# Attention, second norm and output by channels from the second pair on, in a fused attention and feed-forward kernel

### Which function is being tuned?

```python
def layernorm(x):                       # over the 512 channels
    return (x - mean(x)) / sqrt(var(x) + 1e-5)

def wkv(time_decay, time_first, k, v):  # a scan over tokens, state aa, bb, pp
    w, u = -exp(time_decay), time_first
    def step(carry, kv_t):
        aa, bb, pp = carry; kt, vt = kv_t
        ww = u + kt
        q = maximum(pp, ww)
        e1, e2 = exp(pp - q), exp(ww - q)
        y_t = (e1 * aa + e2 * vt) / (e1 * bb + e2)
        ww2 = pp + w
        q2 = maximum(ww2, kt)
        e1b, e2b = exp(ww2 - q2), exp(kt - q2)
        return (e1b * aa + e2b * vt, e1b * bb + e2b, q2), y_t
    ...

def ffn(x1):
    w_up = dequant4bit(w_up_q, w_up_scale).T      # (q - 7.5) * scale
    x2 = relu(x1 @ w_up + b_up + x1 @ w_up_lora_a @ w_up_lora_b)
    w_down = dequant4bit(w_down_q, w_down_scale).T
    return x2 @ w_down + b_down + x2 @ w_down_lora_a @ w_down_lora_b

x = x + wkv(time_decay, time_first, layernorm(x), ctx)
x = x + ffn(layernorm(x))
```

### What was edited?

For the whole pairs x is loaded a second time with channels on the partitions. The row of scales and shifts of the first norm is stored to DRAM and read back to all partitions (`spread`). The exponential, the attention, the residual, the second norm and the output then stay by channels. The second norm's sums over channels are matmuls with a matrix of 1/512 (`mean`, `variance`); its inverse root is found from Ln and Exp and one Newton step. `down` is turned around: the weights are stationary, for the half pairs too, and the hidden values move. All transposes of whole pairs go. The output is stored by channels.

```diff
+            def load_stats(q):
+                for j in range(JT):
+                    sp.dma_start(mix[:, j, :], xs[q, j]).then_inc(x_mix[j], 16)
+
+            def load_channels(q, par, c):
+                sp.dma_start(x_of(par)[:, c, :], xc[q, c]).then_inc(x_ch[c], 16)
+
+            def spread(q):
+
+                w = q - 1
+                sp.wait_ge(ln1_done, q + 2)
+                sp.dma_start(stat_row[q, 0], ln_row[:]).then_inc(row_out, 16)
+                sp.wait_ge(row_out, 16 * w + 16)
+                sp.dma_start(bc[:].rearrange("p w t -> p (w t)"),
+                             scratch[q].broadcast_to([P, 2 * PAIR])).then_inc(bc_in, 16)
...
+            sp.wait_ge(wt_done, 2 * HT)
+            spread(1)
...
+            def pair(p, par):
+                u = p + 1
+                sp.wait_ge(nlo_done, KT * u + KT)
+                load_stats(p + 1)
+                load_v(u + 1, ALL, 0)
+                load_v(u + 1, ALL, 1)
+                for c in range(KT):
+                    store(p - 1, 1 - par, c)
+                for c in range(KT):
+                    sp.wait_ge(stored[c], 16 * p)
+                    load_channels(p + 1, 1 - par, c)
+                spread(p + 1)
+                load_v(u + 1, ALL, 2)
+                load_v(u + 1, ALL, 3)
...
+            def normal(u, par, c):   # c 0, 1 on VectorE, 2, 3 on GpSimd
...
+                nc.vector.tensor_tensor(mix[:, c, :], x_of(par)[:, c, :], bc[:, 0, :], ALU.mult).then_inc(zd_step, 1)
+                dve.wait_ge(zd_step, 2 * w + c + 1)
+                nc.vector.tensor_tensor(mix[:, c, :], mix[:, c, :], bc[:, 1, :], ALU.add).then_inc(zd_done, 1)
...
+            def second_norm(u, par):
+                add_x1(u, par, 1)
+                add_x1(u, par, 2)
+                x1(u, par, 3)
+                add_x1(u, par, 3)
+                sum_low(u)
+                for c in range(KT):
+                    deviate(u, par, c)
+                add_squares(u)
+                square_low(u)
+                root(u)
+                for c in range(KT):
+                    scale(u, c)
...
+            def root_seed(u):
...
+                nc.scalar.activation(kv[:], turn[1][:], ACT.Ln, bias=eps[:, 0:1]).then_inc(seed_step, 1)
+                act.wait_ge(seed_step, 3 * w + 1)
+                nc.scalar.activation(kva[:], kv[:], ACT.Exp, scale=-0.5).then_inc(seed_step, 1)
+                act.wait_ge(seed_step, 3 * w + 2)
+                nc.scalar.activation(past[:], kva[:], ACT.Square).then_inc(seed_step, 1)
...
-                    nc.tensor.matmul(acc[t][:], hi, dn_hi[:, i, :], start=(i == 0), stop=False)
-                    nc.tensor.matmul(acc[t][:], hi, dn_lo[:, i, :], start=False, stop=False)
-                    last = nc.tensor.matmul(acc[t][:], lo, dn_hi[:, i, :], start=False, stop=(i == HT - 1))
...
+                    nc.tensor.matmul(bank, dn_hi[:, i, cut], hi, start=begins, stop=False, skip_group_check=js != ALL)
+                    nc.tensor.matmul(bank, dn_lo[:, i, cut], hi, start=False, stop=False, skip_group_check=js != ALL)
+                    last = nc.tensor.matmul(bank, dn_hi[:, i, cut], lo, start=False, stop=(i == HT - 1),
+                                            skip_group_check=js != ALL)
...
+            def mean(u):
+                pe.wait_ge(slo_done, 2 * (u - 2) + 1)
+                nc.tensor.matmul(turn[0][:], ones[:], sum_hi[:], start=True, stop=False)
+                nc.tensor.matmul(turn[0][:], ones[:], sum_lo[:], start=False, stop=True).then_inc(mean_done, 1)
+
+            def variance(u):
+                pe.wait_ge(slo_done, 2 * (u - 2) + 2)
+                nc.tensor.matmul(turn[1][:], ones[:], sum_hi[:], start=True, stop=False)
+                nc.tensor.matmul(turn[1][:], ones[:], sum_lo[:], start=False, stop=True).then_inc(vari_done, 1)
...
+            for i in range(HT):
+                up(1, SECOND, i)
+                if i < 2:
+                    down(0, FIRST, HT - 2 + i)
+                else:
+                    down(1, SECOND, i - 2)
+                if i == 14:
+                    pe.wait_ge(ones_done, 1)
                     pe.wait_ge(nlo_done, 2 * KT)
...
+                    mean(2)
+            down(1, SECOND, HT - 2)
             down(1, SECOND, HT - 1)
+            variance(2)
 
             def pair(p, is_last):
                 u = p + 1
                 for i in range(HT):
...
                     up(u, ALL, i)
...
+                    if not is_last and i == 12:
+                        pe.wait_ge(dev_done, KT * p)
+                        mean(u + 1)
+                    if not is_last and i == 14:
+                        pe.wait_ge(newton_done, 2 * p)
+                        variance(u + 1)
                     if i >= 2:
                         down(u, ALL, i - 2)
```

More of the change, by code:

```diff
@@ L59, in outputs_before, with h_columns, relu_columns, build @@
 def outputs_before(u, js):
-    return (JT - 1) * (u - 1) - 1 if js == ALL else u
+    return (KT - 1) * u
 def slot(js, i):
-    return i % 3 if js == ALL else i % 2
+    return i % 2 if js == FIRST else i % 3
+def h_columns(js, i):
+    if js == FIRST:
+        return slice(i // 2 % 2 * HALF, i // 2 % 2 * HALF + HALF)
+    return columns(js)
+def relu_columns(js, i):
+    return slice(0, PAIR) if js == ALL else slice(i % 2 * HALF, i % 2 * HALF + HALF)
 def downs_before_hidden(u, js, i):
-    if js != ALL:
-        return HT * u + i - 1
+    if js == FIRST:
+        return max(i - 3, 0)
+    if js == SECOND and i < 3:
+        return (HT - 1, HT, 0)[i]
     return HT * u + max(i - 2, 0)
-def build(nc, x, ctx_t, decay, first, q_up, q_dn, w_scales, b_up, b_dn, lora_rows, lora_cols, out):
+def build(nc, x, x_t, ctx_t, decay, first, q_up, q_dn, w_scales, b_up, b_dn, lora_rows, lora_cols, scratch, out):
     xt = x.rearrange("(n j p) d -> n j p d", p=P, j=JT)
-    ot = out.rearrange("(n j p) d -> n j p d", p=P, j=JT)
+    xs = x.rearrange("(n p j) d -> n j p d", p=P, j=JT)
+    xc = x_t.rearrange("(c p) (n t) -> n c p t", p=P, t=PAIR)
     vt = ctx_t.rearrange("(c p) (n t) -> n c p t", p=P, t=PAIR)
+    ot = out.rearrange("(c p) (n t) -> n c p t", p=P, t=PAIR)
+    stat_row = scratch.rearrange("n o (w p j) -> n o p w j", p=P, j=JT)
     with ExitStack() as ctx:
@@ L165, in build, with x_of, acc_of @@
         y1 = [psum("y1_0"), psum("y1_1")]
-        acc = [psum(f"acc{t}") for t in range(JT)]
+        acc = [psum(f"acc{t}") for t in range(KT)]
+        def x_of(par):
+            return x_odd if par else x_even
+        def acc_of(js, t):
+            if js == ALL:
+                return acc[t][:]
+            return acc[js[0] + t // 2][:, t % 2 * HALF:t % 2 * HALF + HALF]
         par_in = sem("par_in")
@@ L178, in build @@
         x_in = [sem(f"x_in{j}") for j in range(JT)]
+        x_ch = [sem(f"x_ch{c}") for c in range(KT)]
+        row_out = sem("row_out")
+        bc_in = sem("bc_in")
         v_in = [sem(f"v_in{s}") for s in range(2)]
@@ L221, in build @@
         ln2_done = sem("ln2_done")
+        xc_done = sem("xc_done")
+        add_done = sem("add_done")
+        shi_done = sem("shi_done")
+        slo_done = sem("slo_done")
+        mean_done = sem("mean_done")
+        dev_done = sem("dev_done")
+        sq_done = sem("sq_done")
+        vari_done = sem("vari_done")
+        seed_step = sem("seed_step")
+        newton_done = sem("newton_done")
         n_done = sem("n_done")
@@ L311, in _ @@
             load_v(1, SECOND, 3)
-            for n in range(14, 28):
+            for n in range(14, 18):
                 load_weights(n)
+            sp.wait_ge(cols_done, CUTS)
+            for c in range(KT):
+                load_channels(0, 0, c)
+            for n in range(18, 26):
+                load_weights(n)
+            sp.wait_ge(yt_done, JT)
+            sp.wait_ge(res_done, 2 * KT)
+            load_stats(1)
+            load_weights(26)
+            load_weights(27)
             sp.wait_ge(nt_done, 2 * KT)
-            for j in range(JT):
-                load_mix(1, j)
+            for c in range(KT):
+                load_channels(1, 1, c)
             for n in range(28, 30):
@@ L323, in _ @@
                 load_weights(n)
-            for j in range(JT):
-                sp.wait_ge(res_done, j + 1)
-                load_x(1, j)
+            sp.wait_ge(wt_done, 2 * HT)
+            spread(1)
             load_v(2, ALL, 2)
             load_v(2, ALL, 3)
[L329 to L362, removed]
+            def pair(p, par):
[12 more added lines that the diff above has]
+                load_v(u + 1, ALL, 3)
+            with sp.Fori(0, (NPAIR - 2) // 2) as r:
+                pair(2 * r + 1, 1)
+                pair(2 * r + 2, 0)
+            for p in (NPAIR - 2, NPAIR - 1):
+                for c in range(KT):
+                    store(p, p % 2, c)
+            for c in range(KT):
+                sp.wait_ge(stored[c], 16 * NPAIR)
         @block.gpsimd
@@ L396, in wkv @@
```

(153 more changed lines are left out.)

274 lines of the change are left out of this document (156 added, 118 removed).

### Where does the old version spend its time?

One profiled execution on the slowest core, in us unless ns is written; L12 is line 12 of the kernel. 1 busy time (PEld: TensorE's weight loads), 2 busy tenths in 40 slices (PEclk: granted clock), 3 DMA queues, 4 the chain that ended last, 5 costly groups with the idle time before them and its releaser, 6 DMA issues.

```text
span 831.5 us, 10828 instructions
## 1 busy us (share of the span) xinstructions
PE 794.5 (96%) x3856; PEld 655.9 (79%) x3856; DVE 458.3 (55%) x652; ACT 288.5 (35%) x496; POOL 320.4 (39%) x306
## 2 busy tenths in 40 slices
PE   2399998999999999999999999999999999999998
PEld 2387897988888888888888888888888888888886
DVE  7889579539833496148933496247942497220001
ACT  3376763253322432233322532143322432131221
POOL 5367843334431633234331633235331533314221
PEclk9999999999999999999999999999999999999999
DMA  8243610032003200032003200032002310010001
GB/s 254 58 117 103 199 59 1 26 102 76 1 1 127 63 13 0 0 126 76 0 0 114 74 14 0 0 126 76 0 0 60 104 38 0 0 51 1 0 1 50
DMA packets 27078, 43.83 MB, mean 53 GB/s; under 512 B 5456, under 2 KB 6480, under 8 KB 27056
## 3 DMA queue, kind: packets, MB, share of 16 engines
q1 hardware_dynamic: 27056, 43.54, 16.5%
HBM read 35.14 MB, written 8.39 MB: 52 GB/s over the span
## 4 chain that ended last, share of the span: by engine, by line
PE 82%; DVE 0%; issue 0%; DVEq 0%
PE y L994 13%; PE acc L1010 13%; PE y L997 13%; PE acc L1012 13%; PE y L996 13%; PE acc L1011 13%; PE turn L963 1%; PE turn L956 1%; PE y L979 1%; PE turn L979 1%; DVE res L822 0%; DVEq L819 0%
## 5 line engine op out<-in xcount | busy, mean ns | idle before, releaser
L418 POOL TENSOR_TENSOR h_lo<-relu,h_hi 128x512 fp32r<-128x512 f32 (+1 forms) x137 | 166.7, 1217 | 286.3 <-ACT relu L568 246.5
L564 ACT ACTIVATE h_hi<-y,bias_up 128x512 fp32r<-128x512 f32 (+1 forms) x144 | 91.9, 638 | 387.7 <-PE y L997 387.0
L994 PE MATMUL y<-n_hi,up_hi 128*128 128x512 f32 (+1 forms) x576 | 216.1, 375 | 0.0
L996 PE MATMUL y<-n_lo,up_hi 128*128 128x512 f32 (+1 forms) x576 | 213.6, 371 | 0.0
L997 PE MATMUL y<-n_hi,up_lo 128*128 128x512 f32 (+1 forms) x576 | 213.5, 371 | 0.0
L1010 PE MATMUL acc<-dn_hi,h_hi 128*128 128x512 f32 x512 | 206.3, 403 | 3.1 <-POOL h_lo L418 3.0
L1012 PE MATMUL acc<-dn_hi,h_lo 128*128 128x512 f32 x512 | 202.5, 396 | 0.0
L1011 PE MATMUL acc<-dn_lo,h_hi 128*128 128x512 f32 x512 | 202.0, 395 | 0.0
L996 PEld LDWEIGHTS y<-n_lo,up_hi 128*128 128x128 f32 x576 | 109.3, 190 | 20.8
L997 PEld LDWEIGHTS y<-n_hi,up_lo 128*128 128x128 f32 x576 | 109.1, 189 | 20.5
L994 PEld LDWEIGHTS y<-n_hi,up_hi 128*128 128x128 f32 x576 | 109.3, 190 | 20.0
(11 more groups left out here) (85 smaller groups left out, 637.2 us busy)
## 6 DMA issues: line engine op xcount, KB each, us to landing
mix<-in_x SPq DMA_DIRECT2D x32, 256.0 KB, 3.4
xin<-in_x SPq DMA_DIRECT2D x32, 256.0 KB, 2.7
out<-res SPq DMA_DIRECT2D x32, 256.0 KB, 3.2
vin<-in_ctx_t SPq DMA_DIRECT2D x28, 256.0 KB, 3.5
wq_up<-in_q_up SPq DMA_DIRECT2D x16, 256.0 KB, 2.7
wq_dn<-in_q_dn SPq DMA_DIRECT2D x16, 256.0 KB, 2.7
vin<-in_ctx_t SPq DMA_DIRECT2D x8, 128.0 KB, 2.8
res<-in_lora_cols SPq DMA_DIRECT2D x4, 192.0 KB, 5.9
```

Of the source, the lines that this page charges most:

```text
L418: nc.gpsimd.tensor_tensor(h_lo[s][:, cols], relu[:, cols], h_hi[s][:, cols].bitcast(F32), ALU.subtract).then_inc(hlo_done, 1)
L564: nc.scalar.activation(h_hi[slot(js, i)][:, cols], y1[i % 2][:, cols], ACT.Relu, bias=bias_up[:, i:i + 1]).then_inc(hhi_done, 1)
L994: nc.tensor.matmul(y1[i % 2][:, cols], up_hi[:, k, cut], n_hi[:, k, cols], start=(k == 0), stop=False)
L996: nc.tensor.matmul(y1[i % 2][:, cols], up_hi[:, k, cut], n_lo[:, k, cols], start=False, stop=False)
```

### How fast was the old version?

| | |
|---|---|
| median of 3 runs | 833.28 us |
| profiled execution | 833.24 us, its span 831.5 us |
| TensorE busy (PE) | 794.5 us, 96% |
| VectorE busy (DVE) | 458.3 us, 55% |
| ScalarE busy (ACT) | 288.5 us, 35% |
| GpSimd busy (POOL) | 320.4 us, 39% |
| stretch 38 to 118 us | PE 76.36, DVE 61.48, ACT 56.28, POOL 52.16 us |
| stretch 118 to 190 us | PE 68.96, DVE 47.90, ACT 26.41, POOL 28.95 us |
| stretch 380 to 475 us | PE 95.00, DVE 54.07, ACT 30.33, POOL 34.73 us |
| stretch 570 to 665 us | PE 95.00, DVE 54.06, ACT 30.75, POOL 34.30 us |

### Faster or slower?

The kernel now needs 10.7% more time.

The changed kernel took 922.56 us (median of 4 runs, 919.65 to 922.86) against 833.11 us for the kernel before in the same session: 1.1065 times the time, 95% interval 1.1042 to 1.1088. It is 89 us slower, where 10 us less was forecast.

A forecast was written before the change was run, and what follows sets the result against it. From the third pair on TensorE was taken to set the time, busy 95 of 95 us. 833.3 less 19.6 for the transposes plus 10 lost early gave about 823.5 us, 815 to 832 in 8 of 10 cases.

The forecast's parts named there:

- What the transposes were worth: Whole pairs, TensorE: 48 transposes (4.2 us) replaced by four sum matmuls (0.93 us), 3.3 us less for each of six pairs.
- The turned down matmuls: Half-pair feed-forwards: twelve 256-column down matmuls at 0.12 us for six of 512 at 0.23, nearly even, about 1 us in all.
- the added work of VectorE fits: Steady part: fourteen more passes of about 0.7 us, VectorE some 65 of 91 us, results placed two to four blocks ahead.
- The strongest way to the other side: VectorE and ScalarE miss the variance in six pairs, some 3 us each, plus lower clock: about 838 us; slower 0.15.
- the low clock behind it: Part of the slower case: a lower granted TensorE clock after the idle at the transition; no separate size given.
- The early part: Ahead of the steady part: the second pair's first matmul moves from 171.12 to about 181 us, 10 us lost.
- the idle time at the end behind variance, root and scaling: After the half pairs' last down matmul: TensorE waits through variance to scaling and splitting, about 8 us with nothing to run.
- The attention's first product: Second pair's attention: its first product, at 111.14, waits for the scales' DRAM round trip and slips 7 to 8 us.

The follow-up runs named there:

- the run with all three edits: Changed kernel with weight loads ahead of x loads, the exponential in PSUM again and one DRAM round trip only: 842.18 us, ratio 1.0127 to the kernel before.

### Why was the prediction wrong?

The kernel became 89 us slower because VectorE's preparation of the next pair grew longer than the room that TensorE's order leaves for it. In every whole pair but the last TensorE stands 9.3 us before the matmul of the mean, and then runs at half clock (granted 0.50) for 5.3 us, which costs another 2.5. A pair takes 102.3 us in place of 94.6. This steady part makes 51 of the 89 us; the other 38 lie ahead of the second pair's feed-forward and begin with weights that come late.

**What the transposes were worth: near.** The prediction put the gain on TensorE, transposes out and matmuls for the sums in, at 3.3 us for each pair. With four weight loads earlier, the exponential in PSUM and only one round trip of the scales (the later pairs then normalise with the second pair's row and not with their own), TensorE waits at most 0.7 us at the mean, and a pair takes 91.15 us, 3.4 less than before. As 0.54 of it is still stall, TensorE's own work shrank by about 4.0 us. The turned down matmuls cost the same as the old ones, as was said, for 256 columns too (starts 0.12 us apart).

**That the added work of VectorE fits: this is the step that failed.** It was argued from throughput: fourteen passes of about 0.7 us, some 65 of 91 us busy, results placed two to four blocks ahead. VectorE was busy for 75.1 us of each pair, and the result for the mean came 9.3 us after its place. Both the size and the placing were wrong.

- The passes were mis-sized. A pass with both sources in SBUF takes 0.69 us by itself and up to 1.78 us when GpSimd works on SBUF at the same time. The sum took 0.7 us for every pass, and left alone the products with the context, four old passes in each pair, which moved from a PSUM source to an SBUF one and went from 0.69 to 1.78. The surplus in one pair is 9.7 us: 3.3 in the first norm, 4.4 in the products, 2.0 in the sums. That this is near the stall of 9.3 us is no proof that it is all of the cause, as the round trip below has its share. Two runs show the mechanism: with only the exponential written to PSUM again, the product was back at 0.69, the stall at 4.4 to 6.3 us and the kernel 33.8 us faster (888.78 us); with all eight passes of the first norm on VectorE, four more than it had, and GpSimd out of the way, most took 0.69 us, so that eight filled 5.3 to 6.3 us where four had filled 5.7 to 6.4, and the kernel was 15.2 us faster (907.33 us).
- Busy time said nothing about the chain. From the last low part of one pair to the sum of the next there is one line of work: load the rows, statistics, the row of scales out to DRAM and back (VectorE waits 10.7 us), first norm, four attention blocks, sums. It took from 415.2 to 491.9 us in the pair that was read, while TensorE was ready at 482.7 (9.26 us before it went on). With the round trip left out in all later pairs the kernel took 901.83 us, 20.7 less, and the stall was 6.8 us. Of the 10.7 us of that wait 7.5 came back, as waits for x (3.46 us) and for ScalarE's place in its own order (4.06 us).
- There is no free room further on. With the mean and the variance one block later in TensorE's order the stall fell from 9.3 to 3.7 us, but a pair only from 102.3 to 99.3 (902.44 us): the rows of the next pair go into a tile that is free only when this pair's norm is out, so the chain is a circle, which took the whole 102.3 us of a pair, and other waits appeared.

**The strongest way to the other side: the right mechanism, too small.** The prediction named VectorE and ScalarE missing the variance in every pair, with 3 us of stall and 838 us in all, and gave slower 0.15. Its own numbers give more: six times 3 us on top of 823.5 is 841.5, before any loss by the clock. The stall stood at the mean, two blocks earlier, with none at the variance, and was three times as long; and the low clock behind it, which the prediction saw only at the transition, came in every pair.

**The early part: the right sign, a quarter of the size.** The prediction had the second pair's first matmul at 181 us, 10 later than before; it came at 209.0, 37.9 later. Of its terms, the idle time at the end behind variance, root and scaling was 6.7 us (8 were said). The attention's first product slipped by 32.1 us, where 7 to 8 were said for the round trip of the scales: from the statistics of the second pair to that product it is only 5.2 us longer, and the other 26.9 had been lost when the statistics began. What was missed is SyncE's queue: the weight blocks stand in it behind x loads that wait for the attention and the residual, and TensorE stood 8.95 and 7.22 us for weights. It stood 9.0 us more, in three waits, for ScalarE's relu, which it had never waited for before: ScalarE, in its own order, stood up to 7.3 us for VectorE's product. Moving four of the weight loads forward gave 10.4 us in all (912.11 us) and removed most of the first stall only, as the next blocks then stood behind the same x loads. With the exponential in PSUM and one round trip as well, the second pair's first matmul was still 24 us later than before, at 195.3, and the kernel at 842.18 us, 1.3% slower than before (0.98 to 1.56%). Of those 24.2 us, 12.6 lie ahead of the statistics and 8.0 between them and the first product. TensorE's waits there are 10.1 us for weights, 7.1 for ScalarE's relu and 6.7 for the end of the second norm; what each would give back was not isolated by a run.

### What carries over to other kernels?

Taking work off the busiest engine pays only if what replaces it still ends before its place in that engine's order. Follow the chain from one iteration's end to the next one's first use, with every DRAM round trip and every fixed place in a queue, before trusting busy shares. Before an operand moves from PSUM to SBUF, look at what GpSimd does at that moment: here four otherwise unchanged products grew by 1.1 us each. And when loads are added to an in-order queue, ask which loads behind them have someone waiting.

### What did the runs show of the hardware that was not expected?

The first of two colliding passes keeps its time and the second pays: VectorE's 1.79 us ended 0.55 us after GpSimd's product, and where VectorE began first (0.68 us) GpSimd took 1.68 us in place of 1.29. Four more passes on VectorE were faster than four on GpSimd beside it (907.33 against 922.56 us).

A store of 4 KB of scales and its broadcast back to 128 partitions took 7.9 us from the issue at 427.02 to VectorE's start at 434.92, 4.0 of them up to the issue of the read. The rest of VectorE's wait of 10.7 us lies ahead of that issue.

An idle time of 0.5 us before the mean left TensorE's clock at 1.00 (matmul starts and the stretch of 91 us in the run with all three edits); in the stretches read just after 3.7, 4.4, 6.8 and 9.3 us at the mean it was 0.50.
